# A transformer layer on token ids: the last three sequences in pairs of tiles, one row group of the last scores masked by ScalarE and GpSimd, the first steps in another order

**Profile.** One profiled execution on the slowest core, in us unless ns is written; L12 is line 12 of the kernel. 1 busy time (PEld: TensorE's weight loads), 2 busy tenths in 40 slices (PEclk: granted clock), 3 DMA queues, 4 the chain that ended last, 5 costly groups with the idle time before them and its releaser, 6 DMA issues.

```text
span 613.4 us, 16676 instructions
## 1 busy us (share of the span) xinstructions
PE 571.4 (93%) x5983; PEld 462.3 (75%) x5983; DVE 490.9 (80%) x1214; ACT 313.9 (51%) x753; POOL 256.4 (42%) x340
## 2 busy tenths in 40 slices
PE   4779899999999999999999999999999999996777
PEld 4557678787878878787878878787877878784566
DVE  3448698897979798897979798897979798776653
ACT  2674745546555555546555655646564654622020
POOL 5746544537171535527072544527073452310000
PEclk9999999999999999999999999999999999997899
DMA  4100101102020200102020100102020100101011
GB/s 143 56 19 20 35 2 29 42 2 71 2 69 0 68 0 22 47 0 68 0 68 0 59 10 17 51 0 68 0 68 0 35 34 0 36 1 35 2 35 35
DMA packets 14511, 19.17 MB, mean 31 GB/s; under 512 B 2338, under 2 KB 12435, under 8 KB 14483
## 3 DMA queue, kind: packets, MB, share of 16 engines
q1 hardware_dynamic: 11410, 10.40, 5.1%
q0 software_dynamic: 3072, 8.39, 4.7%
HBM read 10.39 MB, written 8.39 MB: 31 GB/s over the span
## 4 chain that ended last, share of the span: by engine, by line
PE 80%; DVE 13%; ACT 3%; issue 3%; DMA 1%; DVEq 0%; POOL 0%; ACTq 0%; POOLq 0%
PE score L1023 11%; PE front L977 11%; PE attn L1066 10%; PE score L1127 10%; PE attn L1079 9%; PE front L990 8%; DVE probs L657 7%; PE score L1136 5%; PE attn L1060 5%; PE attn L1037 2%; PE front L962 2%; PE front L1010 1%; PE cps L1113 1%; DVE state L675 1%; PE cps L1101 1%
## 5 line engine op out<-in xcount | busy, mean ns | idle before, releaser
L657 DVE TENSOR_TENSOR probs<-score,causal 128x512 f32<-128x512 f32 x256 | 159.0, 684 | 31.4 <-PE score L1023 29.7
L423 POOL TENSOR_TENSOR vz<-vraw,vscale 128x256 f32<-128x256 f32 x64 | 44.9, 730 | 106.3 <-DVE vscale L784 106.3
L1023 PE MATMUL score<-qeo,kT 32*128 32x256 f32 x1024 | 74.3, 405 | 0.0
L1066 PE MATMUL attn<-probs,vz 128*32 128x128 f32 x2048 | 69.4, 276 | 5.0 <-DVE state L675 4.6
L368 POOL DMA_INDIRECT rows<-table_in,idx x64 | 62.3, 973 | 27.8 <-issue 14.6
L1079 PE MATMUL attn<-wo,attnT 128*128 128x256 f32 x256 | 70.0, 396 | 2.3 <-DVE attnT L668 2.3
L403 POOL TENSOR_SCALAR xn<-rows,rstd,nmr 128x256 f32<-128x256 f32 x30 | 16.3, 550 | 128.0 <-DVE nmr L808 128.0
L1066 PEld LDWEIGHTS attn<-probs,vz 128*32 128x32 f32 x2048 | 52.5, 110 | 16.6 <-issue 16.6
L1079 PEld LDWEIGHTS attn<-wo,attnT 128*128 128x128 f32 x256 | 44.8, 191 | 19.2 <-issue 12.0
L1023 PEld LDWEIGHTS score<-qeo,kT 32*128 32x128 f32 x1024 | 46.8, 186 | 12.3 <-issue 9.7
L393 POOL TENSOR_TENSOR qsq_low<-rq,qsq_high 128x512 fp32r<-128x512 f32 x32 | 40.5, 1286 | 28.2 <-ACT qsq_high L506 28.1
(11 more groups left out here) (114 smaller groups left out, 1315.4 us busy)
## 6 DMA issues: line engine op xcount, KB each, us to landing
result<-h SPq DMA_DIRECT2D x15, 512.0 KB, 2.9
rows<-table_in,idx POOLq DMA_INDIRECT x64, 2.9
result<-h SPq DMA_DIRECT2D x4, 128.0 KB, 1.8
wff_raw<-w_ff_in SPq DMA_DIRECT2D x1, 374.0 KB
vraw<-w_vb_in SPq DMA_DIRECT2D x1, 272.0 KB, 4.2
ksq<-w_q_in SPq DMA_DIRECT2D x1, 256.0 KB, 3.7
ksq<-w_k_in SPq DMA_DIRECT2D x1, 256.0 KB, 3.9
wo<-w_o_in SPq DMA_DIRECT2D x1, 256.0 KB
```

The lines of the kernel that those rows point to most:

```text
L423: nc.gpsimd.tensor_tensor(v_heads(vz[a.parity], t, 0, PAIRS), v3, s3, ALU.mult) \
L657: nc.vector.tensor_tensor(probs[t % 2][:, g].rearrange("p m e l -> p (m e) l"), score[:, g].rearrange("p m e l -> p (m e) l"), causal[:].u ...
L1023: mm = nc.tensor.matmul(score[:, g, m].rearrange("p e l -> p (e l)"), kT[b.parity][rows_, m, t * P:t * P + P], qeo[b.parity][rows_, m, t]. ...
L1066: mm = nc.tensor.matmul(oT[GP * g:GP * g + GP, m, :], vz[b.parity][:, t, 4 * m + g, DH * odd:DH * odd + 2 * DH], probs[t % 2][:, g, m, odd ...
```

**Timings so far.**

| | before |
|---|---|
| median of three runs | 615.77 us |
| the profiled execution's own time | 615.71 us |
| its span | 613.4 us |
| TensorE matmul busy | 571.4 us, 93% |
| VectorE busy | 490.9 us, 80% |
| ScalarE busy | 313.9 us, 51% |
| GpSimd busy | 256.4 us, 42% |
| the chain that ended last | TensorE 80%, VectorE 13%, ScalarE 3%, issue 3% |
| granted TensorE clock, mean | 0.992 |
| granted clock 540 to 560 us, 560 to 580, 580 to 590 | 0.84, 0.93, 0.96 |

**Task.**

```python
h = table.T[tokens] + bias
x = layernorm(h)
q, k, v = (x @ Wq, x @ Wk, x @ Wv)        # reshaped to heads
beta = sigmoid(x @ Wb + bb)
scores = einsum(l2norm(q), l2norm(k)) * beta * tril(ones)   # no softmax
h = h + einsum(scores, v) @ Wo
y = layernorm(h)
gate = softmax(y @ router_W.T + router_b)  # top 2 kept, divided by their sum
low = [y @ A_e.T for e in experts + shared]
h = h + y @ base_W.T + base_b + sum_e gate_e * (low_e @ B_e.T) + low_shared @ B_shared.T
```

**Modification.** The last three steps are replaced by one written order for each engine (`drain`, with a = sequence 15, b = 14, c = 13). In it the second layer norm's transposes, feed-forward, gate and low-rank products are done for pairs of tiles (`pair_*`), each pair with a place of its own among front and score banks. Of the last sequence's scores VectorE masks three of four row groups; the fourth is copied out of PSUM by ScalarE and masked by GpSimd. The last sequence keeps its rows where the gather left them and uses no copy of h. In the first steps two tiles of sequence 0 are normalised ahead of the others, GpSimd sets the padding of vz earlier, and ScalarE does the query norms of sequence 0 and its copies of h after the copies of sequence 1's q and k. The loop's two steps stay as they are. `a_qk`, `b_heads` and the like keep their work; the gate functions take a slice of tiles (`gates_of`).

```diff
-    for s in range(SEQS - 2, SEQS + 1):
-        step(0, s)
+    drain(Seq(0, SEQS - 1), Seq(0, SEQS - 2), Seq(0, SEQS - 3))
...
+        def pair_banks(c, p):
+
+            if is_last(c) and p == 0:
+                return ffn[:, 2:4, :]
+            if c.number == SEQS - 2 and p == 1:
+                return ffn[:, 0:2, :]
+            return fronts[:]
...
+                nc.gpsimd.memset(vz[0][:], 0.0)
+                nc.gpsimd.memset(vz[1][:], 0.0).then_inc(pad_set, 1)
...
+                    if n and not b:
+                        norm_1(n)
...
+                def mask_copied(b, t):
+
+                    pool.wait_ge(score_copied, t + 1)
+                    nc.gpsimd.tensor_tensor(
+                        probs[t % 2][:, GROUPS - 1].rearrange("p m e l -> p (m e) l"), score_copy[t % 2],
+                        causal[:].unsqueeze(1).broadcast_to([P, KH * 2, P]), ALU.mult).then_inc(masked_copied, 1)
+
+                def drain(a, b, c):
+                    square_low(a, 0)
+                    square_low(a, 1)
+                    halve_q(a, 0)
+                    halve_q(a, 1)
+                    scale_v(a, 0)
+                    scale_v(a, 1)
+                    scale_v(a, 2)
+                    mask_copied(a, 0)
+                    mask_copied(a, 1)
+                    scale_v(a, 3)
+                    mask_copied(a, 2)
+                    mask_copied(a, 3)
+
+                steps(pool, run, drain)
...
+                def copy_scores(b, t):
+
+                    act.wait_ge(scored, b.at(T * GROUPS, GROUPS * (t + 1)))
+                    if t < 2:
+                        act.wait_ge(kn2_done, b.at(1, 1))
+                    else:
+                        act.wait_ge(masked_copied, t - 1)
+                    nc.scalar.activation(score_copy[t % 2], score[:, GROUPS - 1].rearrange("p m e l -> p (m e) l"),
+                                         ACT.Copy).then_inc(score_copied, 1)
...
+                def lead_norm(n):
+
+                    act.wait_ge(lead_var_ready, 1)
+                    nc.scalar.activation(lnv1[:, 0:T // 2], mv1[:, 0:T // 2, 1], ACT.Ln, bias=eps_ln[:, 0:1]) \
+                        .then_inc(lead_ln_done, 1)
+                    act.wait_ge(lead_ln_done, 1)
+                    nc.scalar.activation(rstd1[:, 0:T // 2], lnv1[:, 0:T // 2], ACT.Exp, scale=-0.5) \
+                        .then_inc(lead_rstd_ready, 1)
+                    act.wait_ge(lead_nmr_ready, 1)
+                    for t in range(T // 2):
+                        nc.scalar.activation(xn[:, t, :], rows[n.parity][:, t, :], ACT.Identity,
+                                             bias=nmr1[:, t:t + 1], scale=rstd1[:, t:t + 1]).then_inc(xn_ready, 1)
...
                         square_high(a, 0)
+                        if not b:
+                            take_kT(a, 1)
                         square_high(a, 1)
-                        take_kT(a, 1)
+                        if b:
+                            take_kT(a, 1)
                     if c:
                         take_y(c, 0)
                     if a:
-                        for t in range(T):
-                            take_k(a, t)
+                        take_k(a, 0)
+                        take_k(a, 1)
+                    if n and is_first(n):
+                        lead_norm(n)
                     if n and not b:
                         rstd_1(n)
+                    if a:
+                        take_k(a, 2)
+                        take_k(a, 3)
+                    if n and not b:
                         norm_1(n)
...
-                    if a and not b:
-                        norm_q(a, 0)
-                        norm_q(a, 1)
                     if a:
                         norm_k(a)
                         exp_beta(a)
+                    if a and b:
...
+                    if a and not b:
+                        norm_q(a, 0)
+                        norm_q(a, 1)
+                        keep_h(a)
                     if b:
-                        norm_2(a, b)
-
-                steps(act, run)
+                        norm_2(b)
+
+                def drain(a, b, c):
+                    square_high(a, 0)
+                    square_high(a, 1)
+                    take_kT(a, 1)
+                    take_y(c, 0)
+                    for t in range(T):
+                        take_k(a, t)
+                    take_y(c, 1)
+                    norm_q(a, 0)
+                    norm_q(a, 1)
+                    take_v(a, 0)
+                    take_v(a, 1)
+                    take_v(a, 2)
+                    pair_rstd(b, 0)
+                    take_v(a, 3)
+                    exp_beta(a)
+                    norm_k(a)
+                    pair_norm(b, 0)
+                    exp_logits(c, 0)
+                    pair_take_y(b, 0)
+                    pair_take_aw(c, 0)
+                    copy_scores(a, 0)
+                    copy_scores(a, 1)
+                    pair_rstd(b, 1)
+                    pair_norm(b, 1)
+                    pair_take_y(b, 1)
+                    exp_logits(c, 1)
+                    copy_scores(a, 2)
+                    pair_take_aw(c, 1)
+                    copy_scores(a, 3)
+                    pair_rstd(a, 0)
+                    exp_logits(b, 0)
+                    pair_norm(a, 0)
+                    pair_take_aw(b, 0)
+                    pair_take_y(a, 0)
+                    exp_logits(b, 1)
+                    pair_rstd(a, 1)
+                    exp_logits(a, 0)
+                    pair_take_aw(b, 1)
+                    pair_norm(a, 1)
+                    pair_take_aw(a, 0)
+                    pair_take_y(a, 1)
+                    exp_logits(a, 1)
+                    pair_take_aw(a, 1)
+
+                steps(act, run, drain)
...
-                    for g in range(GROUPS):
+                    for g in range(GROUPS - 1 if is_last(b) else GROUPS):
...
+                                dve.wait_ge(lead_stats, 1)
+                                nc.vector.bn_aggr(mv1[:, 0, :], st1[:, 0, :])
+                                nc.vector.bn_aggr(mv1[:, 1, :], st1[:, 1, :]).then_inc(lead_var_ready, 1)
                                 split_w(wk, 1, wk_loaded)
+                                dve.wait_ge(lead_rstd_ready, 1)
+                                nc.vector.scalar_tensor_tensor(nmr1[:, 0:T // 2], mv1[:, 0:T // 2, 0], -1.0,
+                                                               rstd1[:, 0:T // 2], ALU.mult, ALU.mult) \
+                                    .then_inc(lead_nmr_ready, 1)
...
+                    if n and a and not b:
+                        shift(n, mv1, rstd1, rstd1_ready, nmr1, nmr1_ready)
...
+                def drain(a, b, c):
+                    mask(b, 0)
+                    state_out(b)
+                    y_low(c, 0)
+                    attn_out(b, 0)
+                    mask(b, 1)
+                    residual1(b, 0)
+                    clamp_q(a, 0)
+                    clamp_q(a, 1)
+                    attn_out(b, 1)
+                    y_low(c, 1)
+                    mask(b, 2)
+                    residual1(b, 1)
+                    pair_var(b, 0)
+                    knorm_v(a)
+                    attn_out(b, 2)
+                    pair_shift(b, 0)
+                    mask(b, 3)
+                    beta_logits(a)
+                    residual1(b, 2)
+                    beta_of(a)
+                    gate_a(c, 0)
+                    v_factor(a)
+                    gate_rank(c, 0)
+                    attn_out(b, 3)
+                    gate_b(c, 0)
+                    pair_y_low(b, 0)
+                    gate_c(c, 0)
+                    residual1(b, 3)
+                    mask(a, 0)
+                    state_out(a)
+                    residual2(c, 0)
+                    residual2(c, 1)
+                    pair_var(b, 1)
+                    mask(a, 1)
+                    pair_shift(b, 1)
+                    attn_out(a, 0)
+                    state_sums(a)
+                    gate_a(c, 1)
+                    residual1(a, 0)
+                    gate_rank(c, 1)
+                    pair_y_low(b, 1)
+                    gate_b(c, 1)
+                    attn_out(a, 1)
+                    gate_c(c, 1)
+                    mask(a, 2)
+                    residual1(a, 1)
+                    residual2(c, 2)
+                    residual2(c, 3)
+                    pair_var(a, 0)
+                    mask(a, 3)
+                    pair_shift(a, 0)
+                    gate_a(b, 0)
+                    gate_rank(b, 0)
+                    attn_out(a, 2)
+                    gate_b(b, 0)
+                    gate_c(b, 0)
+                    residual1(a, 2)
+                    gate_a(b, 1)
+                    gate_rank(b, 1)
+                    attn_out(a, 3)
+                    pair_y_low(a, 0)
+                    gate_b(b, 1)
+                    residual1(a, 3)
```

(143 more changed lines are left out.)

325 lines of the change are left out of this document (220 added, 105 removed).

**Outcome.** The edit saved 3.2% of the run time.

| | before | after |
|---|---|---|
| median | 615.86 us (4 runs, 615.35 to 626.41) | 598.00 us (4 runs, 597.62 to 600.45) |
| ratio after / before | | 0.9684, 95% interval 0.9628 to 0.9741 |
| the profiled execution's own time | 615.71 us | 597.62 us |
| its span | 613.4 us | 595.8 us |
| granted TensorE clock, mean | 0.992 | 0.997 |

The ratio and its interval were computed over the runs, a long one of the kernel before (626.41 us) among them; the two medians alone give 0.971, inside the interval.

What follows compares the result with a forecast made beforehand. The prediction took TensorE and VectorE as nearly full in the middle, with savings only at the ends: 615.8 - 3.5 - 4 - 6 = 602.3 us, stated as 602.8 for unseen waits. Range 598.5 to 608.0 us, 8 times in 10.

Steps and rivals of the forecast that it cites:

- Both middle engines full, loop unchanged, change acts on the ends: Middle sequences: TensorE and VectorE both nearly full and left alone; the change acts where the chain passes between engines.
- 3.5 us off at the start: Start: ScalarE's sequence 0 norms and h copies (3.7 us) go behind sequence 1's copies; with early normalisation, 3.5 us less.
- Some returns where ScalarE is late in the next step: Start: part of the 3.7 us moved behind sequence 1's copies was expected back in the next step; no separate size.
- Sequence 15's masks at 556.5 us, then VectorE sets the pace, 4 us less until its last residual: End: with sequence 13 in front banks, masks start at 556.5, not 561.9; VectorE then paces; 4 us less.
- Four masks of 0.62 us off VectorE count in full: Sequence 15's attention: VectorE loses four 0.62 us masks to a ScalarE copy and a POOL multiply; part of the 4 us.
- 20 us behind the last residual become 14, so 6 less: Behind sequence 15's last residual, transposes through store: 20 us for four tiles, about 14 for two, 6 us less.
- The slower road, TensorE idling into its lower clock: Last 55 us: short pair instructions wait, some 20 us of matmuls nearly double, ending near 618 us; chance of slower 0.04.

**Why the kernel became 17.9 us faster, and where the prediction went wrong.**

The main cause: at the end the old order ran the second half of sequences 13, 14 and 15 for four tiles at once and one after the other with sequence 15's attention, and TensorE idled between; in pairs, with banks of their own, they fill each other's waits. From 560 to 580 us TensorE's busy time rose from 13.9 to 18.3 us. Three parts of it were measured by undoing them. The change is worth 17.6 us of span (595.8 against 613.4), 0.6 of them ahead of sequence 14's last masks and 17.0 behind. With sequence 13 put back into the score banks the kernel took 603.5 us, and the part behind those masks was 5.0 us longer than with the whole change; with sequence 15's last half for four tiles at once 602.0 us and 4.2 us; with VectorE masking the fourth row group again 599.0 us and 0.4 us. Added up (each was undone alone) that is 9.6 of the 17.0 us. The other 7.4 were not measured one by one, and how they split stays open: sequence 14 in pairs, sequence 15's key-value products out of the gap (1.1 us by the trace of before), and the lower clock in TensorE's idle stretches (0.84 and 0.93 there before, 1.00 after). Of the clock this is known: the kernel before with filler transposes in those gaps took 618.1 us in ten runs against 617.6 without, and its interval allows a gain of 4.8 us at most. In the one such execution that was profiled, a long one, the way from sequence 13's gate to sequence 15's last residual was 2.2 us shorter.

Point by point, of a forecast of 602.8 us (598.5 to 608.0) for a kernel that took 598.0:

- *Both middle engines full, loop unchanged, change acts on the ends.* Right in what counts: from 70 to 520 us TensorE is busy for 442.3 of 450 us in both traces. VectorE is less full than that, 392 us.
- *3.5 us off at the start.* Wrong as a net sum. The first scores do come 3.6 us earlier (37.8 against 41.4), but only 0.6 us is left at 543 us. "Some returns where ScalarE is late in the next step" was seen; the road by which it returns was not: the deferred copies of h release sequence 2's gather on GpSimd at 41.4 us, and the squares that sequence 1's norm needs stand behind that gather until 49.8. With the query norms of sequence 0, which stand ahead of those copies, done on 8 of 512 columns only, the gather's first step came 1.9 us behind the first scores and not 3.6, and the second tile's heads 10.8 and not 12.6; the kernel's time, 598.0 us, did not show it. What this part is really worth depends on the execution: with the first steps in the old order the kernel took 599.1 to 607.0 us, 602.9 in the median. In the one that was profiled (602.5 us) the clock fell near 28 us and the first scores came 2.1 us later than in the trace of before; VectorE's state sums (the running sums of the key-value products) came late enough to meet GpSimd's subtraction of squares, and one took 2.6 us instead of 0.3.
- *Sequence 15's masks at 556.5 us, then VectorE sets the pace, 4 us less until its last residual.* This is the step that failed. The masks start at 551.2, and the last residual's statistics end at 578.8 and not 591.0: 12.2 us less, of which 0.6 come from the start, so 11.6 against 4. Most of the miss is in the wait ahead of the masks: 10.2 us of it went where the estimate took off 5.4 (556.5 against 561.9). The rest is in the stretch behind, which was to become 1.4 us longer and became 1.4 shorter. The estimate of 556.5 came without a sum; it lies 1.8 us behind the end of sequence 14's last residual and its statistics in the trace of before (554.7), which fits a gate of sequence 13 left where that trace had it. But TensorE is through two tiles of its feed-forward sooner than through four, so the gate's first pair starts at 546.3 and not 549.25, the residual of sequence 14 follows at 550.3 and not 553.9, and the masks come right behind it, where before 7.2 us of transposes, low-rank products, key-value products and scores stood between. So of the 4.8 us missed ahead of the masks 2.9 are that earlier residual (3.5 less the start's 0.6), and the rest is the gap behind it that the estimate kept. With sequence 13 alone put back into the score banks the masks start at 558.6: leaving those banks gives 7.1 of the 10.2 us, of which 2.1 come back in the stretch behind.
- *Four masks of 0.62 us off VectorE count in full.* Wrong in size. With the four masks back on VectorE the last residual came 0.5 us later, not 2.5. GpSimd's masks hold up VectorE's small steps (1.25 us instead of 0.16), 1.5 us in all, so VectorE is relieved of 1.2 us net; and of these only 0.2 show in the stretch, in which TensorE is nearly as full as VectorE or fuller (26.2 and 25.1 of 28 us).
- *20 us behind the last residual become 14, so 6 less.* Right in kind, slightly large: 22.4 us to the end of the span became 17.0, 5.4 less. The 20 us reach only to the last addition, at 611.1 us; the store stands behind it. With the last sequence's four tiles at once again the stretch is 22.2 us.
- *The slower road, TensorE idling into its lower clock.* Did not come: 1.00 from 540 us on, with TensorE nearly always busy.

So two errors of opposite sign, 2.9 us too much at the start and 7.6 too little in sequence 15's attention, left the range 0.5 us too high. That the miss is no larger is luck: with the start priced right and the rest as it was, the forecast would have been 605.7 us.

The rule behind the collision is in the Trainium skill, "SBUF — State Buffer", sections "Who interferes with whom" and "Summary: rules for kernel authors": a VectorE instruction with two SBUF inputs contends with a GpSimd instruction that reads SBUF, and the one that issues second is blocked until the first is done. The traces here agree that it is blocked: the state sum and the gate step both have two SBUF inputs, and the gate step's 1.25 us are about the 1.28 us of the GpSimd mask beside it. They do not agree on the end of the wait, and there the measurement decides: the state sum of 2.6 us waited through two subtractions of GpSimd, and the one of 5.4 us through six instructions back to back, 2.5 us of squares and 2.8 us of bias additions.

**What to carry to other kernels.**

Where a pipeline drains, price what the new order lets start earlier from the first instruction that moves, and follow it to the next wait; here a neighbour that moved 2.9 us by itself was the largest single piece of the 7.6 us that the forecast missed. Before work is deferred on an idle engine, look at which semaphores it releases: here the copies of h held back a gather, and 3.1 of the 3.6 us gained ahead of them were gone by the second tile's heads. An operation on two SBUF inputs on VectorE that is just ahead of a long GpSimd run is fragile: a lead of 1.3 us was enough in the one profiled execution with the old start in which the clock stayed full, and not in the two in which it fell.

**What the runs showed of the hardware.**

- A VectorE step that normally takes 0.16 us took 1.25 beside a GpSimd mask of 1.28 us, and a state sum of 0.3 us took 2.6 us beside two GpSimd subtractions and 5.4 us beside two subtractions and four additions.
- The granted clock fell to about 0.50 in the first 50 us of most profiled executions, at places that differ. With the query norms shortened it fell from 26 to 32 us, although that kernel differs from the changed one only in instructions from about 37 us on, and the changed one kept 1.00 there and fell to 0.50 from 44 to 46 us; with the fourth row group on VectorE, a difference at the very end, it did not fall there at all. No run here tells why.
- The kernel before varied from 614.9 to 626.4 us over its 24 runs, while the four runs of the one with sequence 15's last half at once stayed within 601.9 and 602.2. A state sum that meets GpSimd's work or not is one source of such a spread, as two executions showed; how much of it, no run tells.
